# Attention with the low-rank factors multiplied ahead, three pieces of work on other engines, and new orders of the stages

## The edit

In the first kind, the product of the two factors of each projection is formed once, at the end of the first FFN (a transpose, two matmuls and two copies), and a batch is then projected by one product of its transposed tokens with the 128 x 224 result; the entry "low" is gone. The normalisation "x" goes from VectorE to ScalarE in both kinds. The first cast of q to bf16 is an entry of its own, "cast": on ScalarE in the first kind, on VectorE in the second. The rotation goes from VectorE (six operations for a batch) to GpSimd (four larger ones). The maxima go into the query stack by two transfers instead of four. Both lists are new; in the first kind most entries stand a stage earlier or at another place.

```diff
-    LOW_ORDER = [(2, "split", 1), (5, "s", 7), (3, "nat", 2), (5, "pv", 2), (3, "nat", 3), (3, "nat", 4),
-             (5, "pv", 3), (5, "evac", 1), (1, "proj"), (3, "nat", 5), (2, "stk", 0), (3, "nat", 6), (5, "back"),
-             (5, "norm"), (4, "s", 0), (2, "stk", 1), (4, "s", 1), (4, "s", 2), (1, "rope"), (3, "nat", 7),
-             (5, "oT"), (4, "s", 3), (3, "max"), (4, "pv", 0), (5, "y"), (5, "add"), (4, "s", 4), (4, "s", 5),
-             (4, "pv", 1), (0, "x"), (3, "mT"), (0, "xT"), (1, "split", 0), (4, "evac", 0), (4, "s", 6),
-             (2, "nat", 0), (0, "low"), (2, "nat", 1)]
-    FULL_ORDER = [(5, "back"), (5, "norm"), (4, "s", 2), (3, "nat", 6), (3, "nat", 7), (4, "s", 3), (5, "oT"),
-             (4, "pv", 0), (4, "s", 4), (1, "rope"), (5, "y"), (4, "s", 5), (0, "x"), (3, "max"), (5, "add"),
-             (4, "pv", 1), (3, "mT"), (0, "xT"), (4, "s", 6), (4, "s", 7), (1, "split", 0), (2, "nat", 0),
-             (4, "evac", 0), (2, "nat", 1), (2, "nat", 2), (0, "low"), (1, "stk", 0), (2, "nat", 3), (4, "pv", 2),
-             (3, "s", 0), (2, "nat", 4), (1, "split", 1), (1, "stk", 1), (4, "pv", 3), (4, "evac", 1), (3, "s", 1),
-             (2, "nat", 5), (0, "proj")]
+    LOW_ORDER = [(0, "x"), (4, "s", 2), (4, "s", 3), (4, "pv", 0), (2, "nat", 0), (5, "oT"), (4, "s", 4),
+             (2, "nat", 1), (3, "mT"), (2, "nat", 2), (2, "nat", 3), (1, "cast"), (1, "split", 0), (4, "evac", 0),
+             (4, "pv", 1), (4, "s", 5), (1, "split", 1), (0, "xT"), (5, "y"), (4, "s", 6), (1, "stk", 0),
+             (4, "s", 7), (1, "stk", 1), (2, "nat", 4), (5, "add"), (4, "pv", 2), (3, "s", 0), (3, "s", 1),
+             (0, "rope"), (2, "nat", 5), (4, "pv", 3), (4, "evac", 1), (2, "nat", 6), (0, "proj"), (2, "nat", 7),
+             (4, "back"), (4, "norm"), (2, "max")]
+    FULL_ORDER = [(3, "nat", 3), (4, "s", 1), (5, "evac", 1), (2, "split", 1), (5, "pv", 3), (1, "xT"),
+             (2, "stk", 0), (4, "s", 2), (3, "nat", 4), (5, "back"), (5, "norm"), (3, "nat", 5), (1, "proj"),
+             (3, "nat", 6), (4, "s", 3), (1, "cast"), (4, "pv", 0), (5, "oT"), (3, "nat", 7), (3, "max"),
+             (4, "s", 4), (4, "s", 5), (4, "evac", 0), (5, "y"), (5, "add"), (4, "pv", 1), (2, "nat", 0), (3, "mT"),
+             (4, "s", 6), (2, "nat", 1), (4, "s", 7), (0, "x"), (2, "nat", 2), (1, "stk", 1), (1, "split", 0),
+             (4, "pv", 2), (3, "s", 0)]
...
-            elif name == "low" and self.low:
+            elif name == "proj":
                 eng.wait_ge(self.s_xnT, b + 1)
-                t.matmul(k.PS[0:QL + KVL, 1, 0:S], k.wa[:, :], k.xnT[:, :], start=True,
-                         stop=True).then_inc(self.s_low_ps, 1)
-            elif name == "proj":
-                if self.low:
-                    eng.wait_ge(self.s_low, b + 1)
-                else:
-                    eng.wait_ge(self.s_xnT, b + 1)
                 for j in range(2):
                     tok = slice(j * P, (j + 1) * P)
                     if self.low:
-                        t.matmul(k.PS[:, self.bank + j, 0:D], k.low[0:QL, tok], k.wb[0:QL, 0:D], start=True, stop=True)
-                        last = t.matmul(k.PS[:, self.bank + j, D:D + 96], k.low[QL:QL + KVL, tok],
-                                        k.wb[QL:QL + KVL, D:D + 96], start=True, stop=True)
+                        last = t.matmul(k.PS[:, self.bank + j, 0:self.W], k.xnT[:, tok], k.wab[:, :], start=True, stop=True)
                     else:
                         t.matmul(k.PS[:, self.bank + j, 0:3 * D], k.xnT[:, tok], k.wqkv[:, :], start=True, stop=False)
                         last = t.matmul(k.PS[:, self.bank + j, 0:3 * D], k.onesb[:, :], k.bias[:, 0:3 * D],
...
             elif name == "s":
                 if a == 0:
-                    eng.wait_ge(self.s_mput, 64 * (b - self.b0 + 1))
+                    eng.wait_ge(self.s_mput, 32 * (b - self.b0 + 1))
...
+        qs = k.qs[:, :, :].rearrange("p a (h s d) -> p (a h) s d", s=8, d=DH)
+        r = k.roped(self.low, H + self.KH)
+
+        eng.wait_ge(k.sem("statistics_ready"), self.phase + 1)
 
         def fn(name, a, b, p):
-            if name == "xT":
+            if name == "x":
+                if self.later(b):
+                    eng.wait_ge(self.s_xnT_ps, b)
+                for j in range(2):
+                    i = 2 * (b - self.b0) + j
+                    last = s.activation(k.xn[:, j, :], k.X[:, ds(i, 1), :].squeeze(1), ACT.Identity,
+                                        bias=k.nmr[:, ds(i, 1)], scale=k.rstd[:, ds(i, 1)])
+                last.then_inc(self.s_xn, 1)
+            elif name == "xT":
                 eng.wait_ge(self.s_xnT_ps, b + 1)
                 if self.later(b):
-                    eng.wait_ge(self.s_low_ps if self.low else self.s_proj_ps, b)
+                    eng.wait_ge(self.s_proj_ps, b)
                 s.activation(k.xnT[:, :], k.PS[:, self.bank, 0:S], ACT.Copy).then_inc(self.s_xnT, 1)
-            elif name == "low" and self.low:
-                eng.wait_ge(self.s_low_ps, b + 1)
-                if self.later(b):
-                    eng.wait_ge(self.s_proj_ps, b)
-                s.activation(k.low[:, :], k.PS[0:QL + KVL, 1, 0:S], ACT.Copy).then_inc(self.s_low, 1)
+            elif name == "cast" and self.low:
+                eng.wait_ge(self.s_rope, b + 1)
+                if self.later(b, self.b0 + 1):
+                    eng.wait_ge(self.s_qT, 32 * (b - self.b0))
+                for j in range(2):
+                    last = s.activation(qs[:, j * H:(j + 1) * H, 0:3, :], r[:, j, 0:H, :].unsqueeze(2).broadcast_to([P, H, 3, DH]),
+                                        ACT.Copy)
+                last.then_inc(self.s_cast, 1)
             elif name == "proj":
                 eng.wait_ge(self.s_proj_ps, b + 1)
                 if self.later(b):
...
         def fn(name, a, b, p):
-            if name == "x":
-                if self.later(b):
-                    eng.wait_ge(self.s_xnT_ps, b)
-                for j in range(2):
-                    last = normalise(k, 2 * (b - self.b0) + j, k.xn[:, j, :])
-                last.then_inc(self.s_xn, 1)
-            elif name == "rope" and low:
+            if name == "cast" and not low:
                 eng.wait_ge(self.s_r, b + 1)
-                if self.later(b):
-                    eng.wait_ge(self.s_split_k, b)
-                for j in range(2):
-                    cs = k.cos[:, j, :].unsqueeze(1).broadcast_to([P, n, DH])
-                    sn = k.sin[:, j, :].unsqueeze(1).broadcast_to([P, n, DH])
-                    ch.did(v.tensor_tensor(k.rc[:, j, :, :], r0[:, j], cs, ALU.mult))
-                    ch.did(v.tensor_tensor(k.rs[:, j, :, :], r0[:, j], sn, ALU.mult))
-                ch.settle()
-                rc, rs, rr = (x.rearrange("p a h c -> p (a h) c") for x in (k.rc[:, :, :, :], k.rs[:, :, :, :], r1))
-                ch.did(v.tensor_tensor(rr[:, :, 0::2], rc[:, :, 0::2], rs[:, :, 1::2], ALU.subtract))
-                v.tensor_tensor(rr[:, :, 1::2], rc[:, :, 1::2], rs[:, :, 0::2], ALU.add).then_inc(self.s_rope, 1)
-            elif name == "split" and a == 0:
-                if low:
-                    ch.settle()
-                    eng.wait_ge(self.s_rope, b + 1)
-                else:
-                    eng.wait_ge(self.s_r, b + 1)
                 if self.later(b, self.b0 + 1):
                     eng.wait_ge(self.s_qT, 32 * (b - self.b0))
                 for j in range(2):
-                    ch.did(v.tensor_copy(qs[:, j * H:(j + 1) * H, 0:3, :],
-                                         r[:, j, 0:H, :].unsqueeze(2).broadcast_to([P, H, 3, DH])))
-                ch.settle()
+                    last = v.tensor_copy(qs[:, j * H:(j + 1) * H, 0:3, :],
+                                         r[:, j, 0:H, :].unsqueeze(2).broadcast_to([P, H, 3, DH]))
+                last.then_inc(self.s_cast, 1)
+            elif name == "split" and a == 0:
+                eng.wait_ge(self.s_cast, b + 1)
                 for j in range(2):
                     ch.did(v.tensor_tensor(k.dq[:, j], r[:, j, 0:H, :], qs[:, j * H:(j + 1) * H, 0, :], ALU.subtract))
                 ch.settle()
...
+            if name == "rope" and self.low:
+                eng.wait_ge(self.s_r, b + 1)
+                if self.later(b):
+                    eng.wait_ge(self.s_split_q, b)
+                ch.did(g.tensor_tensor(k.rc[:, :, :, :], r0, cs, ALU.mult))
+                ch.did(g.tensor_tensor(k.rs[:, :, :, :], r0, sn, ALU.mult))
+                ch.settle()
+                g.tensor_tensor(rr[:, :, 0::2], rc[:, :, 0::2], rs[:, :, 1::2], ALU.subtract)
+                g.tensor_tensor(rr[:, :, 1::2], rc[:, :, 1::2], rs[:, :, 0::2], ALU.add).then_inc(self.s_rope, 1)
...
             if name == "mT":
                 sp.wait_ge(self.s_mrow, b + 1)
                 for u in range(2):
-                    for i in range(2):
-                        r = 16 * u + 8 * i
```

(88 more changed lines are left out.)

## What the kernel has to compute

```python
def _L0_attn_ref(x, Wqa, Wqb, Wkva, Wkvb, Wout, bout):   # first kind: 16 heads of 8, causal, s = 256
    q = (x @ Wqa @ Wqb).reshape(b, s, H, D)              # 128 -> 64 -> 128
    kv = (x @ Wkva @ Wkvb).reshape(b, s, KVH, D, 2)      # 128 -> 32 -> 64
    k, v = (kv[..., 0], kv[..., 1])
    q = _rope(q)
    k = _rope(k)
    k = jnp.repeat(k, g, axis=2)
    v = jnp.repeat(v, g, axis=2)
    scores = jnp.einsum('bqhd,bkhd->bhqk', q, k) * scale
    scores = jnp.where(causal[None, None], -jnp.inf, scores)
    w = jax.nn.softmax(scores, axis=-1)
    out = jnp.einsum('bhqk,bkhd->bqhd', w, v).reshape(b, s, E)
    return out @ Wout + bout

def _L1_attn_ref(x, Wqkv, bqkv, Wout, bout):             # second kind: blocks of 128 keys, window of 128 on each side
    qkv = (x @ Wqkv + bqkv).reshape(B, S, 3, H, Dh)
    ...
    scores = jnp.einsum('bhnqd,bhnkd->bhnqk', qb, kwin) * scale
    scores = jnp.where(mask[None, None], scores, jnp.float32(-1e+30))
    attn = jax.nn.softmax(scores, axis=-1)
    out = jnp.einsum('bhnqk,bhnkd->bhnqd', attn, vwin)
    return out @ Wout + bout

x = x + _L0_attn_ref(_layernorm(x, axis=-1), ...)
...
x = x + _L1_attn_ref(_layernorm(x, axis=-1), ...)
```

## Baseline

| | us |
|---|---|
| median of 3 runs | 1505.83 (1505.07 to 1506.68) |
| the profiled execution's own time | 1506.78 |
| its span in the profile | 1505.1 |
| TensorE matmul (PE) busy | 1143.6 (76%) |
| VectorE (DVE) busy | 997.9 (66%) |
| ScalarE (ACT) busy | 788.5 (52%) |
| GpSimd (POOL) busy | 593.9 (39%) |

### Its profile

One profiled execution on the slowest core, in us unless ns is written; L12 is line 12 of the kernel. 1 busy time (PEld: TensorE's weight loads), 2 busy tenths in 40 slices (PEclk: granted clock), 3 DMA queues, 4 the chain that ended last, 5 costly groups with the idle time before them and its releaser, 6 DMA issues.

```text
span 1505.1 us, 34245 instructions
## 1 busy us (share of the span) xinstructions
PE 1143.6 (76%) x11313; PEld 874.8 (58%) x11314; DVE 997.9 (66%) x1978; ACT 788.5 (52%) x1337; POOL 593.9 (39%) x860
## 2 busy tenths in 40 slices
PE   0577569999984777349999924889999735999991
PEld 0355336666652555239999922455555424999991
DVE  5799769999964999663333355898998376333333
ACT  0444215556554443236666661666766624666666
POOL 2122221212100222016767723576677401776671
PEclk9999859999998898759999976899999965999996
DMA  8000024232310000101111132334334010111115
GB/s 257 23 0 0 1 43 66 46 64 43 63 25 1 1 0 0 56 10 46 49 46 48 47 128 56 58 59 79 64 57 75 13 56 11 49 48 47 46 49 180
DMA packets 161959, 75.58 MB, mean 50 GB/s; under 512 B 126539, under 2 KB 153940, under 8 KB 161876
## 3 DMA queue, kind: packets, MB, share of 16 engines
q1 hardware_dynamic: 152404, 55.06, 16.7%
q0 software_dynamic: 9472, 19.42, 4.4%
HBM read 28.69 MB, written 15.86 MB: 30 GB/s over the span
## 4 chain that ended last, share of the span: by engine, by line
PE 51%; DVE 27%; issue 7%; ACT 6%; DMA 3%; POOL 3%; SPq 1%; DVEq 1%; ACTq 0%; POOLq 0%
PE PS L998 18%; PE PS L1018 8%; PE PS L656 4%; PE PS L358 3%; DVE sg L790 2%; PE PS L622 2%; DVE m L790 2%; PE PS L638 2%; PE PS L575 2%; DVE q_amax L266 2%; PE PS L610 1%; ACT pt L1081 1%; DVE q_xn L274 1%; PE PS L988 1%; ACT pt L715 1%
## 5 line engine op out<-in xcount | busy, mean ns | idle before, releaser
L998 PE MATMUL PS<-xTs,pt 128*128 128x128 f32 x2336 | 288.6, 278 | 0.0
L715 ACT ACTIVATE pt<-PS 128x768 f32<-128x768 f32 (+1 forms) x256 | 227.5, 917 | 110.3 <-PE PS L638 58.6
L998 PEld LDWEIGHTS PS<-xTs,pt 128*128 128x128 f32 x2336 | 276.8, 195 | 0.0
L1124 DVE TENSOR_TENSOR pt<-pt,PS 128x512 f32<-128x512 f32 x146 | 100.4, 688 | 238.5 <-PE PS L998 238.5
L1243 POOL DMA_INDIRECT xs<-rows,src x152 | 147.8, 972 | 173.9 <-DVE src L1118 128.1
L1050 ACT ACTIVATE pt<-wgu 128x1024 f32 x148 | 156.2, 1057 | 90.8 <-issue 82.0
L1252 POOL DMA_INDIRECT outs<-ys,dst x144 | 142.4, 989 | 85.6 <-DVE ys L1132 78.5
L790 DVE TENSOR_REDUCE m<-PS 128x4 f32<-128x1024 f32 x128 | 149.1, 1218 | 10.3 <-PE PS L575 9.8
L1018 PE MATMUL PS<-wdn,pt 128*128 x1152 | 152.2, 275 | 0.0
L1018 PEld LDWEIGHTS PS<-wdn,pt 128*128 128x128 f32 x1152 | 140.0, 192 | 0.0
L575 PE MATMUL PS<-tables 64*128 64x128 bf16 (+2 forms) x1536 | 131.8, 251 | 0.0
(11 more groups left out here) (232 smaller groups left out, 2072.8 us busy)
## 6 DMA issues: line engine op xcount, KB each, us to landing
pt<-outs SPq DMA_DIRECT2D x16, 512.0 KB, 4.9
rows<-qT SPq DMA_DIRECT2D x12, 256.0 KB, 2.4
xs<-rows,src POOLq DMA_INDIRECT x152, 2.5
outs<-ys,dst POOLq DMA_INDIRECT x144, 2.3
wgu<-in_L_ffn_w_gate SPq DMA_DIRECT2D x1, 2048.0 KB
wgu<-in_L_ffn_w_up SPq DMA_DIRECT2D x1, 2048.0 KB
wdn<-in_L_ffn_w_down SPq DMA_DIRECT2D x8, 256.0 KB
qT<-hqT SPq DMA_DIRECT2D x128, 4.0 KB
```

The lines of the kernel that those rows point to most:

```text
L715: s.activation(k.pt[:, a % 4, :, 0:w], k.PS[:, self.bank:self.bank + 2, 0:w], ACT.Exp, scale=self.scale).then_inc(self.s_p, 1)
L998: last = t.matmul(k.PS[:, 1 + 2 * p + w, c * P:(c + 1) * P], k.wst[:, 1 - p, w, c * P:(c + 1) * P], k.xTs[:, p, :], start=True, stop=True)
L1124: v.tensor_tensor(k.hs[:, p, :], k.sgs[:, p, :], k.PS[:, 2 + 2 * p, :], ALU.mult).then_inc(self.s_h, 1)
```

## Forecast, written ahead of the run

Both attentions were taken as bound by TensorE and VectorE together, the first afterwards by TensorE alone. Terms -22 (first attention), -6 (second), -2 (filling and draining), +2 (forming the product) gave -28 us: 1478 us, range 1460 to 1496.

## Measured

The edit saved 1.8% of the run time.

| | before | after |
|---|---|---|
| median, us | 1506.26 (1505.07 to 1508.37, 4 runs) | 1479.22 (1475.41 to 1482.48, 4 runs) |
| span of the profiled execution, us | 1505.1 | 1477.4 |

The ratio is 0.982, with a 95% interval of 0.9806 to 0.9835: the kernel is 27 us faster.

What follows compares the result with a forecast made beforehand.

Steps and rivals of the forecast that it cites:

- TensorE as the only limit of the first attention: First attention: VectorE falls from 13.6 to near 10.3 us a batch, leaving TensorE alone as limit at 13.4 us of work.
- The size of the product: First attention: old matmuls 2.55 us a batch, fused product four of about 0.38 us, 1.5 us; TensorE loses 1.05 us.
- halved TensorE's idle time: First attention: with TensorE's idle share halved, a batch takes 13.8 us, 1.4 us less.
- Sixteen times a batch: First attention: 1.4 us less a batch, counted over 16 batches as 22 us gained.
- Filling and draining: First attention: the shorter pipeline, with the way back in stage 4, saves some 2 us in filling and draining.
- Two transfers in place of four are off the path: Transfers of the maxima into the query stack: two in place of four are off the path; no time assigned.
- The second attention, 6 us from VectorE's relief: Second attention: VectorE loses under 1 us of 14.7; a third of 1.1 us idle a batch goes, 6 us over 16.
- The forecast's rival: Both attentions: GpSimd rotation and extra ScalarE work hold up TensorE, 1 us more a batch, 1536 us; slower: chance 0.09.
- The product at the end of the FFN: End of the first FFN: forming the product of the factors, a serial chain of about five short steps, costs 2 us.

## Afterwards

### Why the total came out as forecast, and where its terms did not

The time, 1479.22 us, lies within 2 us of the forecast of 1478 us. The forecast was built on 22 us from steady steps of the first attention, 2 us from filling and draining, 6 us from the second attention, and 2 us lost to forming the product. Measured by blocks they were 21.4 us for the first attention in all, 6.4 us for the second, and 0.6 us lost. The total is right; several of the terms are so by cancelling errors, and one step failed. For the parts of the first attention, whose pipeline has six stages, its time is cut at the first and at the eleventh addition to x: filling, ten batches with all stages at work, and draining.

**The main cause.** It is the fused product, which takes matmul work off TensorE in a block that TensorE limits. It is worth 14.0 of the 27 us: with the two products put back, the first attention took 274.5 us in place of 260.5 us, and with the fused product alone in the kernel before, 267.9 us in place of 281.9 us. Both ways give 14.0 us, but that they agree so well is chance, as the sums are made up differently: beside the new list and the moved work, 11.2 us of it came in the ten batches and 2.3 us in filling; in the kernel before, 6.5 and 6.8 us. The remaining 7.4 us of the first attention come from the moved work and the new list together. Most of it is draining, which took 56.8 to 60.6 us in the five kernels with the new list and 64.8 to 68.1 us in the three with the old one.

**TensorE as the only limit of the first attention: right in the main.** The forecast had VectorE fall away as second limit and TensorE stay. With the two products put back, TensorE's busy time grew by 11.8 us over the ten batches and their time by 11.2 us, so TensorE does set the pace. With the product alone and all other work still on VectorE, TensorE's busy time fell by as much, 11.8 us, but the time by 6.5 us only, with VectorE busy 94%. Yet VectorE did not fall away: the forecast put its work at 10.3 us a batch, and it was 11.9 us (13.8 us before), 87% of the time. Put back on VectorE, the normalisation costs 6.6 us of the block, and the rotation, at a place where its input is ready, 1.5 us (3.1 us in the ten batches). The new list with all the work on VectorE was not run, so whether the list alone would do is not shown.

**The size of the product: near, by two errors of one kind.** The forecast took the old products as 2.55 us a batch, the sum of the busy times of three groups of matmuls, and the new ones as four matmuls of 0.38 us each, 1.5 us, and so the saving as 1.05 us. But matmuls overlap: the four last 379 ns each and keep TensorE busy for 1.02 us, and the groups of the old ones overlap too. TensorE's busy time over ten batches changed by 11.8 us with the product alone, in either kernel, or 1.2 us a batch. With the whole change it fell from 14.5 to 13.1 us. The forecast also halved TensorE's idle time of 0.7 us a batch; it stayed at 0.6 us. The two misses cancel in a batch: 13.8 us was forecast, 13.7 us measured.

**Sixteen times a batch: wrong as a count.** The gain of a steady batch, 1.4 us, was multiplied by all 16 batches. A pipeline of six stages has 21 steps for 16 batches, and only 11 of them have all stages. The ten batches between the first and the eleventh addition gave 14.8 us (152.0 to 137.2 us), not 22 us for the block.

**Filling and draining, 2 us forecast: mis-sized.** The start of the block to its first addition took 64.4 us before and 64.5 us after, so filling gave nothing; from the eleventh addition on it took 65.5 us before and 58.8 us after, so draining gave 6.7 us. This miss and the one before it cancel in good part: 24 us forecast, 21.4 us measured. The forecast's reason, that a batch's way back stands a stage earlier, fits a gain in draining, but no run moves that alone.

**"Two transfers in place of four are off the path": wrong, the step that failed.** In the second attention of the changed kernel, four transfers in place of two cost 15.5 us (313.3 against 297.8 us), more than twice what the whole change gained there. The transfer queue is busy 2.69 us with four and 1.27 us with two, the new list has only five entries of TensorE between sending the maxima and needing them (the old one eight), and TensorE waited 1.4 us a batch, where it waits 0.2 us with two. The forecast gave no row for this term. In the old list, where 4.3 us lay between the first transfer and its reader, TensorE hardly waited, so it is the new list that puts the transfers on the path.

**The second attention, 6 us from VectorE's relief: size right, reason not as told.** No part of the change is worth a share there that could be added up. With the old list it took 312.1 us, with the normalisation on VectorE 312.9 us, with four transfers 313.3 us, with all three as they were 304.2 us, and with all three changed 297.8 us. Each two without the third are worse than none. Steady batches hardly changed (16.07 to 15.93 us, or 2 us over 16); the rest of the 6.4 us lies in filling and draining, where no run took it apart. That the sum still gave 6 us is luck. The forecast's rival, that moved work holds up TensorE because each engine walks a fixed list, is real as a mechanism: with the old lists and the new division of work the kernel took 1535.85 us, slower than before. It did not come about in the change, which has new lists.

**The product at the end of the FFN: 2 us forecast, under 1 us measured.** Its last copy ended at 178.66 us of the span, VectorE's last statistics of the block, beside which it ran, at 177.90 us: 0.8 us of it stuck out. By the blocks it was 0.6 us, but that block differs by up to 4 us from run to run.

What stays open: how the 7.4 us divide between the new list and the moved work, of which the first cast of q on ScalarE was never taken back alone; whether the two transfers matter in the first attention too (not run), and whether other places in the list would make the second attention with four transfers as fast as before; the runs show only that this list needs two.

### What to carry to other kernels

In a software pipeline whose order is a fixed list, count the gain of a steady batch only for the batches that go by with all stages at work (here 10 of 16), and filling and draining by themselves (here 0 and 6.7 of 21.4 us). Take an engine's saving from its union of busy time, not from the durations of its instructions or the sum of its groups. Moving work to an idle engine is no gain by itself: it adds a hand-over, and only a list with room for it (here 39 us between old and new list in the first attention) turns the freed time into speed. Before calling a transfer off the path, measure the distance between its issue and its first reader in the new order, not in the old.

### What the runs showed of the hardware

**Small operations of VectorE lengthen beside GpSimd.** The two operations on 128 x 32 elements that prepare the maxima took 594 and 573 ns where GpSimd rotates. With the rotation on VectorE (groups by line, 260 to 420 us) they took a third of that:

```profile
L797 DVE SCALAR_TENSOR_TENSOR hqT<-m,hqT 128x32 bf16<-128x32 f32 x11 | 2.1, 192 | 0.4
L796 DVE TENSOR_SCALAR hqT<-m 128x32 bf16<-128x32 f32 x11 | 2.0, 181 | 0.4
```

The timeline of the changed kernel shows them beside GpSimd's rotation, whose operations take as long:

```profile
312.99 0.64 DVE L782 TENSOR_SCALAR hqT<-m 128x32 bf16<-128x32 f32 x1
313.67 0.61 DVE L783 SCALAR_TENSOR_TENSOR hqT<-m,hqT 128x32 bf16<-128x32 f32 x1
```

```profile
312.92 0.68 POOL L829 TENSOR_TENSOR r<-rc,rs 128x192 f32<-128x192 f32 x1
313.56 0.68 POOL L830 TENSOR_TENSOR r<-rc,rs 128x192 f32<-128x192 f32 x1
```

Each of these small operations ends within 0.05 us of the GpSimd operation beside it. In the last two batches of the block, where GpSimd does nothing, the first one is short in the changed kernel too (shortest, median and longest of twelve, in ns):

```profile
L782 DVE TENSOR_SCALAR hqT<-m x12: 181/633/641, 270.9 to 421.7; 128x32 bf16<-128x32 f32 x12
```

In the kernel before, it took 394 ns beside a GpSimd operation of 0.43 us. So VectorE's load falls by less than the work moved off it: it was 13.8 us a batch before; the rotation, the first cast and the normalisation, 3.4 us by their groups, moved away, and 11.9 us stayed, not 10.4 us. The two small operations and a copy beside them, which went from 0.26 to 0.42 us, lengthen by 0.8 us together, about half of the difference; the rest is that the moved operations overlapped their neighbours, so that their durations add up to more than the busy time they took. In the second attention the subtraction "dq" on 128 x 128 elements took 417 ns before, 658 ns after and 801 ns with the normalisation on VectorE. The Trainium skill, "SBUF — State Buffer", section "🔬 SBUF: two separate sides", says that VectorE (in some of its modes, or with two inputs in SBUF) and GpSimd take a port pair in turn, for a whole instruction each; the pairs of rows above agree with it.

**The reductions from PSUM do not lengthen.** The row maxima took 953 ns before and 955 ns after in the first attention, 1218 and 1220 ns in the second, with GpSimd at more than twice its busy time in the first.

**The price of a small transfer at its queue.** In the second attention the transfer queue is busy 1.27 us with two transfers of 8 KB and 2.69 us with four of 4 KB: for the same 16 KB in all, twice the number takes twice the time.
